# Selective scan of an audio tower: GpSimd weighs two states in one operation, and makes a fourth state's drive

## The chip, the cores and the metric

The kernel runs on one core of a Trainium2 chip, as one launch. The metric is the device time of that launch in microseconds (us). Engines go by the profile's names: PE is TensorE, DVE is VectorE, ACT is ScalarE, POOL is GpSimd, and SP is the queue that issues the DMAs.

## The reference, cut to what matters

The whole program is an audio tower: a tokenizer, a Mamba block, a small mixture of experts, an attention block and a wide mixture of experts. The change touches only the selective scan in the Mamba block. For 64 sequences of 248 positions, 256 channels and 16 states per channel, it is:

```python
def step(h, inp):
    dt_t, B_t, C_t, u_t = inp
    dA = jnp.exp(dt_t[..., None] * A)
    h = dA * h + (dt_t * u_t)[..., None] * B_t[:, None, :]
    y = jnp.einsum('bds,bs->bd', h, C_t)
    return (h, y)
...
y = jnp.swapaxes(ys, 0, 1) + D_param * u
y = y * _silu(z)
```

The product `dt * u * B` is called the drive of a state below, `exp(dt * A)` its decay, and `h * C` its part of y.

## The kernel before

**Tiling.** Stages run one after the other, each in a scope of its own; `scan` is the third. It takes the sequences two at a time, so there are 32 pairs. The 256 channels lie on 128 partitions in two halves (KH = 2), and the two sequences of a pair lie along the free axis (PAIR = 496 columns). One operation on both halves has 128x992 elements, one on a single half 128x496. The 16 states of a pair follow one another.

**One state n of a pair** goes through five engines:
- SP loads the state's B and C rows (`rates`), broadcast over the partitions, into `bc[n % 8]`: `load_rates`, L837 for the states whose drive PE makes (C alone) and L841 for the others.
- The drive is made by DVE (L1064, from `dtu_ps` and `bc`), or by POOL (L1127, states 5, 9, 13), or by PE (L938, states 7, 10, 12, 15). DVE makes the drive of state n+1 ahead of the scan of state n.
- ACT computes the decay (L989) into one PSUM bank for each half, so it waits until the scan of the state before has read that half.
- DVE runs the scan, one instruction for each half (L1086), into `state[n % 4]`.
- POOL multiplies the state by C (`weigh`, L1137) into `part[n % 4]`, and PE adds that to `y_ps` by matmuls with the identity (`add_up`, L893).

**Between pairs.** After the scan of state 2 of the next pair, DVE reads the finished `y_ps` and gates it (`gate`, L1092). For that it waits until PE has added all 16 parts of the pair before, and only after it do the drive of state 4 and the scan of state 3 follow. POOL multiplies dt by u for the next pair (L1113) after it has weighed state 8.

**POOL's order in a pair**, before: w0, d5, w1, w2, w3, w4, d9, w5, w6, w7, w8, the product L1113, d13, w9, ..., w15, where w is a weighing and d a drive.

**SP's order in a pair.** `refill(n)` waits until state n is weighed and then loads the rows of state n+8 into the place that became free. All DMAs of the stage stand in this one queue:

```python
def pair(t, s):
    for n in range(EARLY + 2):
        refill(t, s, n)
    if not is_job(t, s, 0):
        sp.wait_ge(gated_ready, number(t, s))
        if not is_job(t, s, PAIRS - 1):
            load(*job_after(t, s))
            load_columns(*job_after(t, s))
        store(*job_before(t, s))
    for n in range(EARLY + 2, STATES):
        refill(t, s, n)
```

With EARLY = 3 the refills 0 to 4 come first, then `load` (the next pair's inputs, 1488 KB, L823), `load_columns` (eight small DMAs of B as columns, by the helper line L200), `store` (two DMAs, L200), and then refills 5 to 15. Refill 5 brings the rows of state 13.

**Order on PE.** Behind the addition of states 1, 4, 6 and 8 PE makes the drives of states 7, 10, 12 and 15.

Of the kernel before, what the change touches and what calls it, by code (L numbers as in the profile page):

```python
# [748 lines left out]
def scan(nc, io, spill, rates, mixed, ident):  # L749
# [7 lines left out]
    DEPTH = 4  # L757
    RING = 8
    POOL_DRIVES = (5, 9, 13)
# [9 lines left out]
    with Scope(nc, "scan") as sc:  # L769
# [7 lines left out]
        bc = [sc.sb(f"bc{r}", [P, 2, PAIR]) for r in range(RING)]  # L777
        drive = [sc.sb(f"drive{r}", [P, KH, PAIR]) for r in range(DEPTH)]
        pdrive = [sc.sb(f"pdrive{r}", [P, KH, PAIR]) for r in range(2)]
        state = [sc.sb(f"state{r}", [P, KH, PAIR]) for r in range(DEPTH)]  # L780
        part = [sc.sb(f"part{r}", [P, KH, PAIR]) for r in range(DEPTH)]
# [32 lines left out]
        with nc.Block() as block:  # L814
            @block.sync
            def _(sp):
# [17 lines left out]
                def load_rates(t, s, n):  # L834

                    if n in PE_DRIVES:
                        sp.dma_start(bc[n % RING][:, 1, :],  # L837
                                     rates[bass.ds(number(t, s), 1), n, 1, :].broadcast_to([P, PAIR])
                                     ).then_inc(bc_in[n % RING], 16)
                        return  # L840
                    sp.dma_start(bc[n % RING][:, :, :].rearrange("p x c -> p (x c)"),  # L841
                                 rates[bass.ds(number(t, s), 1), n:n + 1].rearrange("a n x c -> (a n) (x c)")
                                 .broadcast_to([P, 2 * PAIR])).then_inc(bc_in[n % RING], 16)
# [41 lines left out]
            def _(pe):  # L885
# [3 lines left out]
                def add_up(t, s, n):  # L889

                    pe.wait_ge(parted, number(t, s) * STATES + n + 1)
                    for k in halves:
                        last = pe.matmul(y_ps[:, k, 0:PAIR], ident[:, :], part[n % DEPTH][:, k, :], start=False,  # L893
                                         stop=(n == STATES - 1), skip_group_check=True)
                    last.then_inc(summed, 1)
# [148 lines left out]
            def _(dve):  # L1044
# [13 lines left out]
                def make_drive(t, s, n):  # L1058

                    if n not in DVE_DRIVES:  # L1060
# [3 lines left out]
                    dve.tensor_tensor(drive[n % DEPTH][:, :, :], dtu_ps[:, :, 0:PAIR],  # L1064
                                      over_tiles(bc[n % RING][:, 0, :], KH), ALU.mult).then_inc(driven, 1)

                def run(t, s, n):
# [5 lines left out]
                    elif n in PE_DRIVES:  # L1073
                        source = shared_ps
                    else:
                        dve.wait_ge(driven, number(t, s) * NDVE + DVE_DRIVES.index(n) + 1)
                        source = drive[n % DEPTH]
                    if n >= DEPTH or not is_job(t, s, 0):

                        dve.wait_ge(parted, count - DEPTH + 1)  # L1080
                    for k in halves:
# [4 lines left out]
                        dve.tensor_tensor_scan(state[n % DEPTH][:, k, :], factor[:, 0:PAIR], source[:, k, 0:PAIR], 0.0,  # L1086
# [22 lines left out]
            def _(pool):  # L1109
# [6 lines left out]
                def make_drive(t, s, n):  # L1116
# [10 lines left out]
                    pool.tensor_tensor(pdrive[at % 2][:, :, :], dtu[s][:, :, :], over_tiles(bc[n % RING][:, 0, :], KH),  # L1127
                                       ALU.mult).then_inc(pool_driven, 1)

                def weigh(t, s, n):  # L1130
                    count = number(t, s) * STATES + n
                    pool.wait_ge(bc_in[n % RING], laps(t, s, n))
                    pool.wait_ge(scanned, (count + 1) * KH + KH)
                    if n >= DEPTH or not is_job(t, s, 0):

                        pool.wait_ge(summed, count - DEPTH + 1)
                    pool.tensor_tensor(part[n % DEPTH][:, :, :], state[n % DEPTH][:, :, :],  # L1137
                                       over_tiles(bc[n % RING][:, 1, :], KH), ALU.mult).then_inc(parted, 1)

                def pair(t, s):  # L1140
                    for n in range(STATES):
                        if n + LEAD in POOL_DRIVES:
                            make_drive(t, s, n + LEAD)
# [1504 lines left out]
```

## Time and profile before

| | us |
|---|---|
| median of three runs | 3730.3 |
| lowest and highest run | 3727.5, 3730.33 |
| profiled execution, its own time | 3720.45 |
| its span from the first to the last instruction | 3718.6 |

In the page of the profile, part 1 gives each engine's busy time over the whole span, and part 5 the costliest groups of instructions: busy time and mean of one, then the idle time just before them and what ended it. The timeline of one engine lists instructions in order of time, merged where the same kind follows itself: start, length of the merged stretch, and at the end how many there are. Two neighbouring instructions of one engine overlap a little in the records, so the time that one costs is read from start to start. The table by stretches gives busy time for each engine and the granted TensorE clock (PEclk, 1.00 is 2.4 GHz, 0.50 is 1.2 GHz).

### The profile page before, as it was taken

What the parts mean: (1) busy time and instruction counts of PE and PEld (TensorE: products, weight loads), DVE (VectorE), ACT (ScalarE), POOL (GpSimd) and SP (SyncE); (2) the same over time, 40 slices, a digit from 0 to 9 for tenths busy, and PEclk for the clock granted to TensorE, in tenths of its full rate; (3) what the DMA queues carried; (4) which work ended last, traced back from release to release, by engine and by line L of the source; (5) the groups of instructions that cost most, each with busy time, mean ns of one, the idle gap of its engine ahead of it and who ended that gap; (6) DMA issues with size and microseconds to landing.
All of it is one profiled execution on the core that took longest, in us unless ns stands there. A gap on an engine that the chain in (4) does not pass through costs nothing. (4 is left out here: it accounts for less than half of the span.)

```text
span 3718.6 us, 71471 instructions
## 1 busy us (share of the span) xinstructions
PE 3242.4 (87%) x20426; PEld 1975.1 (53%) x20426; DVE 2709.5 (73%) x3850; ACT 1902.9 (51%) x3820; POOL 2168.1 (58%) x1311
## 2 busy tenths in 40 slices
PE   8969985888888888888888685999898985999999
PEld 4445543454554454454445474566576864555555
DVE  2459986999999999999999587344454236656565
ACT  2237764666666666666666463444343543334343
POOL 2237776999999999999999553222221112222222
PEclk9979987999999999999999895999898985999999
DMA  2224445666665656666666341100100113333332
GB/s 83 77 98 170 173 169 178 188 191 187 189 190 188 192 190 188 190 188 187 189 190 190 91 108 48 26 25 25 30 26 23 44 50 67 78 71 72 72 71 59
DMA packets 274493, 443.43 MB, mean 119 GB/s; under 512 B 123256, under 2 KB 206568, under 8 KB 266216
## 3 DMA queue, kind: packets, MB, share of 16 engines
q1 hardware_dynamic: 274408, 442.37, 39.7%
q8 instruction: 44, 0.72, 0.1%
q14 instruction: 41, 0.34, 0.0%
HBM read 358.44 MB, written 79.74 MB: 118 GB/s over the span
## 5 line engine op out<-in xcount | busy, mean ns | idle before, releaser
L1137 POOL TENSOR_TENSOR scan.part<-scan.state,scan.bc 128x992 f32<-128x992 f32 x512 | 1156.3, 2299 | 55.3 <-DVE scan.state L1086 27.6
L893 PE MATMUL scan.y_ps<-scan.part,keep.ident 128*128 128x496 f32 x2048 | 987.4, 622 | 65.9 <-POOL scan.part L1137 65.5
L989 ACT ACTIVATE scan.decay_ps<-scan.ins,scan.a_neg 128x494 f32<-128x494 f32 x768 | 513.1, 673 | 450.5 <-DVE scan.state L1086 450.4
L893 PEld LDWEIGHTS scan.y_ps<-scan.part,keep.ident 128*128 128x128 f32 x2048 | 387.3, 203 | 554.1 <-issue 345.3
L1086 DVE TENSOR_TENSOR_SCAN scan.state<-scan.decay_ps,scan.drive 128x496 f32<-128x496 f32 x576 | 645.3, 1164 | 9.0 <-ACT scan.decay_ps L989 9.0
L2572 POOL TENSOR_TENSOR moe2.accT<-moe2.accT,moe2.wy 128x256 f32<-128x256 f32 x217 | 157.1, 724 | 442.0 <-DVE moe2.wy L2539 442.0
L2496 ACT ACTIVATE moe2.hid<-moe2.hid_ps,moe2.b 128x256 f32<-128x256 f32 x496 | 207.8, 470 | 341.9 <-PE moe2.hid_ps L2445 341.9
L2528 DVE TENSOR_SCALAR moe2.hid<-moe2.hid_ps,moe2.b 128x256 f32<-128x256 f32 x496 | 217.2, 479 | 189.6 <-PE moe2.hid_ps L2445 189.5
L1064 DVE TENSOR_TENSOR scan.drive<-scan.dtu_ps,scan.bc 128x992 f32<-128x992 f32 x288 | 334.8, 1163 | 8.1 <-ACT scan.dtu_ps L974 7.9
L938 PEld LDWEIGHTS scan.shared_ps<-scan.diag,scan.dtuT 124*128 124x128 f32 x2048 | 250.6, 193 | 79.0 <-issue 76.9
L2445 PE MATMUL moe2.hid_ps<-moe2.now,moe2.w 64*128 64x256 f32 x1984 | 283.7, 405 | 5.4 <-ACT moe2.now L2509 5.4
L1086 DVE TENSOR_TENSOR_SCAN scan.state<-scan.decay_sb,scan.shared_ps 128x496 f32<-128x496 f32 x256 | 287.3, 1161 | 0.0
L2456 PE MATMUL moe2.y_ps<-moe2.hid,moe2.w 128*64 128x256 f32 x1984 | 270.0, 393 | 8.2 <-DVE moe2.hid L2528 8.2
L938 PE MATMUL scan.shared_ps<-scan.diag,scan.dtuT 124*128 124x124 f32 x2048 | 254.6, 277 | 14.4 <-DVE scan.state L1086 14.3
L1086 DVE TENSOR_TENSOR_SCAN scan.state<-scan.decay_ps,scan.pdrive 128x496 f32<-128x496 f32 x192 | 216.3, 1166 | 21.8 <-POOL scan.part L1137 21.8
L2445 PEld LDWEIGHTS moe2.hid_ps<-moe2.now,moe2.w 64*128 64x128 f32 x1984 | 172.6, 187 | 104.2 <-issue 89.1
L1127 POOL TENSOR_TENSOR scan.pdrive<-scan.dtu,scan.bc 128x992 f32<-128x992 f32 x96 | 220.5, 2297 | 6.3 <-POOL scan.dtu L1113 5.9
L2456 PEld LDWEIGHTS moe2.y_ps<-moe2.hid,moe2.w 128*64 128x64 f32 x1984 | 120.9, 136 | 127.2 <-issue 91.1
L908 PE MATMUL scan.shared_ps<-scan.half_out,scan.gated 128*124 128x64 f32 x512 | 92.7, 359 | 104.7 <-ACT scan.dtuT L995 103.3
L1878 ACT ACTIVATE moe1.a_sb<-moe1.a_ps,moe1.b 128x256 f32<-128x256 f32 x248 | 104.0, 470 | 152.9 <-PE moe1.a_ps L1818 152.9
L989 ACT ACTIVATE scan.decay_sb<-scan.ins,scan.a_neg 128x494 f32<-128x494 f32 x256 | 169.0, 696 | 15.7 <-DVE scan.state L1086 11.9
L1004 ACT ACTIVATE scan.diag<-keep.ident,scan.bT 124x124 f32<-124x124 f32 x512 | 159.9, 383 | 8.9 <-DMA scan.bT<-rates 8.9
(284 smaller groups left out, 5234.4 us busy)
## 6 DMA issues: line engine op xcount, KB each, us to landing
scan.bc<-rates SPq DMA_DIRECT2D x384, 496.0 KB, 4.4
scan.ins<-spill SPq DMA_DIRECT2D x32, 1488.0 KB, 8.0
spill<-min.kept SPq DMA_DIRECT2D x32, 992.0 KB
scan.bc<-rates SPq DMA_DIRECT2D x128, 248.0 KB, 3.7
moe2.gates<-spread SPq DMA_DIRECT2D x62, 512.0 KB, 6.2
spill<-min.steps SPq DMA_DIRECT2D x32, 496.0 KB
tok.xt<-xT SPq DMA_DIRECT2D x16, 512.0 KB, 4.4
min.x<-turned.normT SPq DMA_DIRECT2D x32, 124.0 KB, 2.4
```

Of the source, the lines that this page charges most:

```text
L893: last = pe.matmul(y_ps[:, k, 0:PAIR], ident[:, :], part[n % DEPTH][:, k, :], start=False, stop=(n == STATES - 1), skip_group_check=True)
L938: last = pe.matmul(shared_ps[:, k, q * HALF:(q + 1) * HALF], dtuT[0:HALF, k, q, :], diag[j][0:HALF, q, :], start=True, stop=True)
L989: act.activation((kept_decay if n in PE_DRIVES else decay)[k][:, :, 1:L], dt[:, :, 1:L], ACT.Exp, scale=a_neg[:, k, n:n + 1]).then_inc(dec ...
L1004: act.activation(diag[j][0:HALF, q, :], ident[0:HALF, 0:HALF], ACT.Copy, scale=bT[s][0:HALF, j, q:q + 1]).then_inc(laid, 1)
L1064: dve.tensor_tensor(drive[n % DEPTH][:, :, :], dtu_ps[:, :, 0:PAIR], over_tiles(bc[n % RING][:, 0, :], KH), ALU.mult).then_inc(driven, 1)
L1086: dve.tensor_tensor_scan(state[n % DEPTH][:, k, :], factor[:, 0:PAIR], source[:, k, 0:PAIR], 0.0, ALU.mult, ALU.add).then_inc(scanned, 1)
L1127: pool.tensor_tensor(pdrive[at % 2][:, :, :], dtu[s][:, :, :], over_tiles(bc[n % RING][:, 0, :], KH), ALU.mult).then_inc(pool_driven, 1)
L1137: pool.tensor_tensor(part[n % DEPTH][:, :, :], state[n % DEPTH][:, :, :], over_tiles(bc[n % RING][:, 1, :], KH), ALU.mult).then_inc(parted, 1)
L2445: last = pe.matmul(hid_ps[e % 2][a][:, k * COLS:(k + 1) * COLS], w1[rows[a], at:at + P], now[s][rows[a], :], start=True, stop=True, skip_g ...
L2456: last = pe.matmul(y_ps[e % 2][a * D:(a + 1) * D, 0:COLS], w2[:, e, k, :], hid[e % 2][k][:, a, :], start=(k == 0), stop=(k == KE - 1))
L2496: last = act.activation(hid[e % 2][k][:, 0, :], hid_ps[e % 2][0][:, k * COLS:(k + 1) * COLS], ACT.Relu, bias=b1[:, e, k:k + 1])
L2528: last = dve.tensor_scalar(hid[e % 2][k][:, 1, :], hid_ps[e % 2][1][:, k * COLS:(k + 1) * COLS], b1[:, e, k:k + 1], 0.0, ALU.add, ALU.max)
```

## The change

- POOL weighs states n and n+1 (n even) in one operation of 128 x 2 x 2 x 496 elements, which waits for both scans and both `bc` places, and raises `parted` by 2. There are 8 such operations in a pair instead of 16.
- `state` and `part` become one tile each with eight places; `bc` becomes one tile with its eight places. DVE's scan of state n waits until state n-6 is weighed (`LAG = 6`; before, state n-4). `drive` keeps four places.
- The drive of state 11 moves from DVE to POOL (`POOL_DRIVES`). POOL's order becomes: d5, w0+1, w2+3, d9, w4+5, d11, w6+7, d13, w8+9, the product L1113, w10+11, w12+13, w14+15.
- SP's `refill` and `pair`, PE's and ACT's orders and DVE's gate are not edited.

```diff
-    DEPTH = 4
+    DEPTH, LAG, DRIVES = 8, 6, 4
     RING = 8
-    POOL_DRIVES = (5, 9, 13)
+    POOL_DRIVES = (5, 9, 11, 13)
...
-        bc = [sc.sb(f"bc{r}", [P, 2, PAIR]) for r in range(RING)]
-        drive = [sc.sb(f"drive{r}", [P, KH, PAIR]) for r in range(DEPTH)]
+        bc = sc.sb("bc", [P, RING, 2, PAIR])
+        drive = [sc.sb(f"drive{r}", [P, KH, PAIR]) for r in range(DRIVES)]
...
-        state = [sc.sb(f"state{r}", [P, KH, PAIR]) for r in range(DEPTH)]
-        part = [sc.sb(f"part{r}", [P, KH, PAIR]) for r in range(DEPTH)]
+        state = sc.sb("state", [P, DEPTH, KH, PAIR])
+        part = sc.sb("part", [P, DEPTH, KH, PAIR])
...
-                    if n >= DEPTH or not is_job(t, s, 0):
-
-                        dve.wait_ge(parted, count - DEPTH + 1)
+                    if n >= LAG or not is_job(t, s, 0):
+
+                        dve.wait_ge(parted, count - LAG + 1)
...
                 def weigh(t, s, n):
+
                     count = number(t, s) * STATES + n
-                    pool.wait_ge(bc_in[n % RING], laps(t, s, n))
-                    pool.wait_ge(scanned, (count + 1) * KH + KH)
+                    for one in (n, n + 1):
+                        pool.wait_ge(bc_in[one % RING], laps(t, s, one))
+                    pool.wait_ge(scanned, (count + 2) * KH + KH)
                     if n >= DEPTH or not is_job(t, s, 0):
 
-                        pool.wait_ge(summed, count - DEPTH + 1)
-                    pool.tensor_tensor(part[n % DEPTH][:, :, :], state[n % DEPTH][:, :, :],
-                                       over_tiles(bc[n % RING][:, 1, :], KH), ALU.mult).then_inc(parted, 1)
+                        pool.wait_ge(summed, count - DEPTH + 2)
+                    of, ring = n % DEPTH, n % RING
+                    rate = bc[:, ring:ring + 2, 1, :].unsqueeze(2).broadcast_to([P, 2, KH, PAIR])
+                    pool.tensor_tensor(part[:, of:of + 2, :, :], state[:, of:of + 2, :, :], rate,
+                                       ALU.mult).then_inc(parted, 2)
 
                 def pair(t, s):
-                    for n in range(STATES):
-                        if n + LEAD in POOL_DRIVES:
-                            make_drive(t, s, n + LEAD)
+                    for n in range(0, STATES, 2):
+                        if n + 1 + LEAD in POOL_DRIVES:
+                            make_drive(t, s, n + 1 + LEAD)
                         weigh(t, s, n)
```

## Rows read from the trace of the kernel before

**Rows 1.** Page, part 1: busy us of each engine over the span.
```profile
PE 3242.4 (87%) x20426; PEld 1975.1 (53%) x20426; DVE 2709.5 (73%) x3850; ACT 1902.9 (51%) x3820; POOL 2168.1 (58%) x1311
```

**Rows 2.** Table by stretches, from the first gate to the last but one: 30 pairs.
```profile
core 0: us, PE busy (x) PEld busy (x) DVE busy (x) ACT busy (x) POOL busy (x), PEclk, DMA share, GB/s
642.17:2034.92 1392.75, 1233.13 (x4560) 693.75 (x4560) 1370.82 (x1261) 875.36 (x1650) 1349.03 (x601) 0.94 0.61 189
```

**Rows 3.** Timeline of DVE: gates (L1092) and the scans beside them.
```profile
598.80 3.34 DVE L1086 TENSOR_TENSOR_SCAN scan.state<-scan.decay_ps,scan.drive 128x496 f32<-128x496 f32 x3
...
642.17 1.15 DVE L1092 TENSOR_TENSOR scan.gated<-scan.ins,scan.y_ps 128x992 f32<-128x992 f32 x1
...
1524.19 1.16 DVE L1092 TENSOR_TENSOR scan.gated<-scan.ins,scan.y_ps 128x992 f32<-128x992 f32 x1
...
1526.38 4.42 DVE L1086 TENSOR_TENSOR_SCAN scan.state<-scan.decay_ps,scan.drive 128x496 f32<-128x496 f32 x4
...
2034.92 1.16 DVE L1092 TENSOR_TENSOR scan.gated<-scan.ins,scan.y_ps 128x992 f32<-128x992 f32 x1
...
2077.41 1.19 DVE L1092 TENSOR_TENSOR scan.gated<-scan.ins,scan.y_ps 128x992 f32<-128x992 f32 x1 [7.73 <-PE scan.y_ps L893]
```

**Rows 4.** Timeline of POOL: one pair, and the last stretch of the stage.
```profile
1524.41 9.24 POOL L1137 TENSOR_TENSOR scan.part<-scan.state,scan.bc 128x992 f32<-128x992 f32 x4
1533.61 2.30 POOL L1127 TENSOR_TENSOR scan.pdrive<-scan.dtu,scan.bc 128x992 f32<-128x992 f32 x1
1535.86 9.04 POOL L1137 TENSOR_TENSOR scan.part<-scan.state,scan.bc 128x992 f32<-128x992 f32 x4
1544.84 2.31 POOL L1113 TENSOR_TENSOR scan.dtu<-scan.ins 128x992 f32<-128x992 f32 x1
1547.68 2.29 POOL L1127 TENSOR_TENSOR scan.pdrive<-scan.dtu,scan.bc 128x992 f32<-128x992 f32 x1 [0.53 <-POOL scan.dtu L1113]
1549.92 18.02 POOL L1137 TENSOR_TENSOR scan.part<-scan.state,scan.bc 128x992 f32<-128x992 f32 x8
...
2059.62 15.76 POOL L1137 TENSOR_TENSOR scan.part<-scan.state,scan.bc 128x992 f32<-128x992 f32 x7
```

**Rows 5.** Timeline of SP: refill 4 to refill 5 of one pair, then of another.
```profile
1533.89 0.33 SPq L837 DMA_DIRECT2D scan.bc<-rates  x1
1534.48 0.33 SPq L823 DMA_DIRECT2D scan.ins<-spill  x1
1535.02 6.48 SPq L200 DMA_DIRECT2D scan.bT<-rates  x8
1541.74 0.90 SPq L200 DMA_DIRECT2D mixed<-scan.out_sb  x2
1543.06 1.42 SPq L841 DMA_DIRECT2D scan.bc<-rates  x2
...
1766.78 0.33 SPq L837 DMA_DIRECT2D scan.bc<-rates  x1
...
1776.69 1.07 SPq L841 DMA_DIRECT2D scan.bc<-rates  x2
```

**Rows 6.** Instructions of line L841: from the issue of a DMA to its landing.
```profile
DMA to landing us min/median/max: 3.3/4.4/12.1
```

**Rows 7.** Page, part 5: POOL's and DVE's groups.
```profile
L1137 POOL TENSOR_TENSOR scan.part<-scan.state,scan.bc 128x992 f32<-128x992 f32 x512 | 1156.3, 2299 | 55.3 <-DVE scan.state L1086 27.6
...
L2572 POOL TENSOR_TENSOR moe2.accT<-moe2.accT,moe2.wy 128x256 f32<-128x256 f32 x217 | 157.1, 724 | 442.0 <-DVE moe2.wy L2539 442.0
```

**Rows 8.** Groups of instructions by line, POOL: a stage behind the scan.
```profile
L1371 POOL TENSOR_TENSOR mout.x<-mout.mix,mout.xn 124x512 f32<-124x512 f32 x16 | 20.3, 1269 | 32.0 <-DMA mout.mix<-mixed 22.4 <-DVE mout.norm_cen L75 9.6
```

**Rows 9.** Timeline of PE: additions of two states and of one, at either clock.
```profile
1482.48 5.90 PE L893 MATMUL scan.y_ps<-scan.part,keep.ident 128*128 128x496 f32 x8
...
2053.80 3.50 PE L893 MATMUL scan.y_ps<-scan.part,keep.ident 128*128 128x496 f32 x8
...
2075.44 1.93 PE L893 MATMUL scan.y_ps<-scan.part,keep.ident 128*128 128x496 f32 x4 [0.31 <-POOL scan.part L1137]
```

**Rows 10.** Table by stretches: TensorE's clock around the gate at 1477.80.
```profile
1475.00:1476.00 1.00, 1.00 (x8) 0.71 (x7) 1.00 (x2) 0.33 (x1) 1.00 (x2) 1.00 0.79 185
...
1481.00:1482.00 1.00, 1.00 (x7) 1.00 (x7) 1.00 (x2) 0.68 (x1) 1.00 (x1) 0.50 0.37 83
...
1490.00:1491.00 1.00, 1.00 (x5) 0.55 (x4) 1.00 (x2) 1.00 (x4) 1.00 (x2) 1.00 1.16 173
```

More of the change, by code:

```diff
@@ L836, in load_rates @@
                     if n in PE_DRIVES:
-                        sp.dma_start(bc[n % RING][:, 1, :],
+                        sp.dma_start(bc[:, n % RING, 1, :],
                                      rates[bass.ds(number(t, s), 1), n, 1, :].broadcast_to([P, PAIR])
@@ L840, in load_rates @@
                         return
[L841 removed]
+                    sp.dma_start(bc[:, n % RING, :, :].rearrange("p x c -> p (x c)"),
                                  rates[bass.ds(number(t, s), 1), n:n + 1].rearrange("a n x c -> (a n) (x c)")
@@ L892, in add_up @@
                     for k in halves:
-                        last = pe.matmul(y_ps[:, k, 0:PAIR], ident[:, :], part[n % DEPTH][:, k, :], start=False,
+                        last = pe.matmul(y_ps[:, k, 0:PAIR], ident[:, :], part[:, n % DEPTH, k, :], start=False,
                                          stop=(n == STATES - 1), skip_group_check=True)
@@ L1063, in make_drive @@
                     dve.wait_ge(bc_in[n % RING], laps(t, s, n))
-                    dve.tensor_tensor(drive[n % DEPTH][:, :, :], dtu_ps[:, :, 0:PAIR],
-                                      over_tiles(bc[n % RING][:, 0, :], KH), ALU.mult).then_inc(driven, 1)
+                    dve.tensor_tensor(drive[n % DRIVES][:, :, :], dtu_ps[:, :, 0:PAIR],
+                                      over_tiles(bc[:, n % RING, 0, :], KH), ALU.mult).then_inc(driven, 1)
                 def run(t, s, n):
@@ L1076, in run @@
                         dve.wait_ge(driven, number(t, s) * NDVE + DVE_DRIVES.index(n) + 1)
-                        source = drive[n % DEPTH]
-                    if n >= DEPTH or not is_job(t, s, 0):
-                        dve.wait_ge(parted, count - DEPTH + 1)
+                        source = drive[n % DRIVES]
+                    if n >= LAG or not is_job(t, s, 0):
+                        dve.wait_ge(parted, count - LAG + 1)
                     for k in halves:
@@ L1085, in run @@
                         factor = decay_sb[k] if n in PE_DRIVES else decay_ps[k]
-                        dve.tensor_tensor_scan(state[n % DEPTH][:, k, :], factor[:, 0:PAIR], source[:, k, 0:PAIR], 0.0,
+                        dve.tensor_tensor_scan(state[:, n % DEPTH, k, :], factor[:, 0:PAIR], source[:, k, 0:PAIR], 0.0,
                                                ALU.mult, ALU.add).then_inc(scanned, 1)
@@ L1126, in make_drive @@
                         pool.wait_ge(scanned, ((number(t, s) - 1) * STATES + POOL_DRIVES[before] + 1) * KH + KH)
-                    pool.tensor_tensor(pdrive[at % 2][:, :, :], dtu[s][:, :, :], over_tiles(bc[n % RING][:, 0, :], KH),
+                    pool.tensor_tensor(pdrive[at % 2][:, :, :], dtu[s][:, :, :], over_tiles(bc[:, n % RING, 0, :], KH),
                                        ALU.mult).then_inc(pool_driven, 1)
```

## The prediction

> **What bounds the kernel now.** I read the busy shares first: over the whole span PE is the busiest engine [rows 1], but that is an average over stages. The gates of DVE mark the pairs of the scan: the first stands at 642.17 and the thirty-first at 2034.92, so 30 pairs take 1392.75 us, 46.4 us each [rows 2, 3]. In that stretch DVE is busy for 1370.82 us (98%) and POOL for 1349.03 (97%), PE for 1233.13 [rows 2]. So two engines are full at once, and the change takes work from one and gives it to the other. Four scans on end take 4.42 us, the record of one is about 1.16, so one costs (4.42 - 1.16) / 3 = 1.09 from start to start; gate and one drive lie between 1524.19 and 1526.38, again 1.09 each [rows 3]. A pair has 32 scans, 9 drives and a gate: 42 x 1.085 = 45.6 us. The missing 0.8 comes from POOL. Eight weighings on end take 18.02 us, so one costs (18.02 - 2.30) / 7 = 2.246 [rows 4]; POOL has 20 such operations in a pair, 44.9 us.
>
> The view that decides is the timeline of SP beside that of POOL. Refill 4 is issued at 1533.89, 0.24 after the four weighings (states 1 to 4) end at 1533.65 [rows 4, 5]. Then come the next pair's inputs, the eight columns, which hold SP for 6.48 us, and the two stores, and refill 5 leaves at 1543.06, 9.17 later [rows 5]. It brings the rows for state 13, whose drive POOL starts at 1547.68, 4.62 after the issue and 0.53 after POOL was free [rows 4, 5]. The row puts this wait down to POOL's own product, which was done; what landed then is the DMA, whose median to landing is 4.4 [rows 6]. So already now refill 5 arrives just when POOL asks for it. The same issue-to-issue distance at 1766.78 is 9.91 [rows 5], the longest of the 30 pairs; their mean is 9.2.
>
> **The parts of the change.**
> Fewer, longer weighings. No row has POOL at 1984 columns. The means at 256, 512 and 992 columns are 0.724, 1.269 and 2.299 us [rows 7, 8], so a column costs (2.299 - 1.269) / 480 = 2.146 ns and the fixed part is 0.17 us. The long operation would take 2.299 + 992 x 2.146 ns = 4.43 us in the record and 4.37 from start to start. Bounds: 4.49 if nothing is saved (2 x 2.246), and below by 2 x 2.246 less the whole fixed part, 4.32. I take 4.37: the three sizes lie on one line. The saving is 8 x 0.12 = 1 us of POOL a pair.
> The Trainium skill, GPSIMD Engine Reference, section 3.1, has a tensor_tensor of 2048 fp32 columns at 4497 ns. By that the long weighing would be about 4.36 us, an estimate from that page, and my sum would be lower by some 12 us; no run here shows that size yet.
>
> The fourth drive. It takes 1.085 us of 45.6 from DVE and puts 2.245 on POOL. If each engine merely had to finish its work, DVE would need 44.5 a pair and POOL 8 x 4.37 + 5 x 2.245 = 46.2, so even that view leaves 0.2 us a pair at most: POOL becomes the fuller one.
>
> The deeper buffers. DVE may run six states ahead. This costs nothing itself; it gives no time either, because the gate after state 2 still needs all 16 parts of the pair before, which holds DVE to three states past the last one weighed.
>
> The path from gate to gate. Let G be the start of a gate. The four scans behind it are of states 3 and 4; state 3 ends at G + 2.19 + 2.17 + 0.08 = G + 4.45 [rows 3]. Weighing 2+3 cannot start before that. Before, everything up to state 2 was weighed without regard to it, which is why this loop had room. POOL then does: 2+3 until G + 8.8, drive 9, 4+5, drive 11, 6+7, drive 13, 8+9, the product, 10+11, 12+13, 14+15: seven long and four short, 7 x 4.37 + 4 x 2.245 = 39.6. PE must add both states of the last one: the row of two states is 3.50, of one 1.93, and between POOL's last end (2059.62 + 15.76 = 2075.38) and the gate at 2077.41 lie 2.03 for one, so 2.03 + 1.57 = 3.6 for two [rows 3, 4, 9]. Sum 4.45 + 39.6 + 0.06 + 3.6 = 47.7: without any other wait the loop is 1.3 us a pair longer than now.
>
> SP's refills. This is the larger term. Refill 4 now waits for the weighing 4+5, where it waited for state 4 alone. POOL finishes 4+5 at G + 4.45 + 4.37 + 2.245 + 4.37 + 0.06 = G + 15.5; before, state 4 ended at 1533.65 = G + 9.5 (after w1 to w4, which did not wait for the scan of 5) [rows 3, 4]. Two refills now fall due together, and the second of each burst leaves some 0.6 us after the first, as 1533.89 to 1534.48 is [rows 5]. POOL does drive 5 and 0+1 right behind 14+15, whose end is G - 3.6, and drive 5 too waits about 1 us for the second row of a burst, so 0+1 ends about G - 3.6 + 1 + 6.6 = G + 4.0. Refill 1 goes out behind it and lands (0.24 + 0.6 + 4.4, [rows 6]) at G + 9.3, where POOL asks for it for drive 9 at G + 8.8. That is a wait of 0 to 1.2; I take 0.5. So refill 4 leaves at G + 16.2, refill 5 9.2 later at G + 25.4, and its rows land 4.3 later (between the 3.3 of [rows 6] and 4.62 of the pair shown) at G + 29.7. POOL has finished 6+7 at about G + 22.6 and stands still for some 7 us, with all later weighings and SP's refills behind it. From drive 13 on: 2 x 2.245 + 4 x 4.37 + 0.06 = 22.0, then PE's 3.6. The period is 29.7 + 22.0 + 3.6 = **55.3 us** against 46.4, 8.9 more.
>
> What hides beside it. DVE meets the lag wait in front of state 14 (needs 8+9, about G + 36.3), then has state 14, 15, 0, 1 and 2 with their four drives, 14 x 1.085 = 15.2, until G + 51.5, under the 55.3. PE makes drive 12 only behind addition 6, G + 25 or so, which delays scan 12 by about 2 us, also under that. The next pair's inputs leave at G + 16.8 and are needed at G + 36: hidden.
>
> The ends. The first pair has no loads between its refills: state 3 is scanned by 598.80 + 2.25 = 601.05 [rows 3], so its gate comes at 601.05 + 39.6 + 0.06 + 3.6 = 644.4 instead of 642.17, +2.2. The last pair has only the stores there and no product: 4.45 + 0.5 + 39.6 - 2.2 + 0.06 + 3.6 = 46.0 against 2077.41 - 2034.92 = 42.5 [rows 3], +3.5. Other stages are untouched.
>
> **Sum.** 30 x (55.3 - 46.4) = 267, plus 5.7, is +272 us. The profiled execution took 3720.45, so 3993; the median of the runs is 9.85 above it, so 4003 by the median, 7.3% slower.
>
> **Rivals.**
> A, refills are no limit. SP's 9.2 us are mostly the wait inside the column DMAs (6.48 for eight), and these share the queue with large transfers [rows 5]. With the refills spaced otherwise it could shrink. Only if refill 4 to 5 took under about 2.5 us would drive 13 find its rows (7 us less stall), and then the loop of 47.7 stands: 3730.3 + 30 x 1.3 + 5 = 3775. Against it: the distance was 8.8 to 9.9 in all 30 pairs. A partial form is a distance of 7.5: 50 us less than my sum.
> B, the clock. PE stood still for about 3 us around the gate at 1477.80 and the granted clock then went from 1.00 (2.4 GHz) to 0.50 (1.2 GHz) and back to 1.00 by 1490 [rows 10]; at the lower level two states took 5.90 instead of 3.50 [rows 9]. The new stall leaves PE idle for 7 us or more, so the clock will fall near G + 36. If it is still down at the last addition, each pair is 2.4 to 3 us longer: 4003 + 30 x 3 = 4093. Against it: 15 us of nearly full work come between.
> C, the other side: DVE sets the pace. It would need 41 x 1.085 = 44.5 us a pair, 3730.3 - 30 x 1.9 = 3673. The point at which it decides: seven long weighings and four short ones must fit into 44.5 - 4.45 - 3.66 = 36.4, so a long one may cost 3.9 at most, and refill 5 must leave by G + 16, ahead of the columns. Against it: the three sizes on a line, and SP's order, which is not edited.
>
> **How the numbers follow.** Forecast 0.76, A 0.09 (another 0.02 at no change, if the long weighing comes near 4.2 too), B 0.08, C 0.05. The range: below by a distance of 8 us (-36), no wait at drive 9 (-15) and a quicker landing (-25): 3925. Above by 4.49 for each of six long weighings (+22), a wait of 1.2 at drive 9 (+21), and most of B: 4100. A and C stay outside. About 0.2% is what a measurement of this kernel can tell from no change; faster 0.05, same 0.03, slower 0.92.
>
> **What would show it.** Right: gates 55 us apart in the middle of the scan; POOL idle for about 7 us before its drive L1127 of state 13 and DVE waiting on POOL; refill 4 at G + 16 and refill 5 some 9 us behind it; the long weighing at 4.4 us; DVE busy near 80% in the scan; PE's clock at 0.50 after POOL's stall. Wrong: gates 47 to 48 us apart (A), the lower clock at the last addition (B), DVE still 98% busy (C), or a long weighing far from 4.4.

## The result, and the profile after

The changed kernel takes 4026.9 us (median of four runs, 4023.0 to 4030.8) against 3728.9 for the kernel before (median of four, 3724.6 to 3730.3; the 3730.3 of the table ahead is the median of three of them): a ratio of 1.080, 95% interval 1.0785 to 1.082. The forecast was 4003, range 3925 to 4100. The profiled execution has a span of 4020.8 us.

The page of the changed kernel, part 1 (busy us of each engine), and from part 5 the groups of the scan (busy, mean ns of one, then the idle time before them and what ended it):

```profile
PE 3282.2 (82%) x20426; PEld 1995.0 (50%) x20426; DVE 2685.5 (67%) x3818; ACT 1898.4 (47%) x3820; POOL 2204.4 (55%) x1087
...
L893 PE MATMUL scan.y_ps<-scan.part,keep.ident 128*128 128x496 f32 x2048 | 1032.8, 649 | 404.9 <-POOL scan.part L1141 404.1
L1141 POOL TENSOR_TENSOR scan.part<-scan.state,scan.bc 128x1984 f32<-128x1984 f32 x256 | 1120.4, 4390 | 22.1 <-DVE scan.state L1086 21.6
...
L1127 POOL TENSOR_TENSOR scan.pdrive<-scan.dtu,scan.bc 128x992 f32<-128x992 f32 x128 | 293.2, 2291 | 304.9 <-DMA scan.bc<-rates 291.2
```

POOL's and DVE's busy times hardly moved against [rows 1]. What is new is idle time: 305 us of POOL in front of its drives, and 291 of them ended by the landing of `bc` rows. The whole loss, 298 us, has about that size.

The table by stretches, from the first gate to the last but one (columns as in [rows 2]):

```profile
643.54:2333.24 1689.70, 1275.81 (x4561) 715.89 (x4560) 1348.44 (x1232) 869.77 (x1650) 1383.67 (x391) 0.87 0.50 156
```

30 pairs take 1689.7 us, 56.3 each, where they took 46.4 [rows 2, 3]. DVE is busy for 80% of it and POOL for 82%.

The timeline of POOL through one pair, whose gate stands at 1487.72 and the next one at 1542.72 (it answers to [rows 4]):

```profile
1485.08 2.30 POOL L1127 TENSOR_TENSOR scan.pdrive<-scan.dtu,scan.bc 128x992 f32<-128x992 f32 x1 [1.30 <-DMA scan.bc<-rates]
1487.32 4.39 POOL L1141 TENSOR_TENSOR scan.part<-scan.state,scan.bc 128x1984 f32<-128x1984 f32 x1
1492.37 4.39 POOL L1141 TENSOR_TENSOR scan.part<-scan.state,scan.bc 128x1984 f32<-128x1984 f32 x1 [0.65 <-DVE scan.state L1086]
1497.19 2.30 POOL L1127 TENSOR_TENSOR scan.pdrive<-scan.dtu,scan.bc 128x992 f32<-128x992 f32 x1 [0.43 <-DMA scan.bc<-rates]
1499.45 4.38 POOL L1141 TENSOR_TENSOR scan.part<-scan.state,scan.bc 128x1984 f32<-128x1984 f32 x1
1503.79 2.29 POOL L1127 TENSOR_TENSOR scan.pdrive<-scan.dtu,scan.bc 128x992 f32<-128x992 f32 x1
1506.04 4.39 POOL L1141 TENSOR_TENSOR scan.part<-scan.state,scan.bc 128x1984 f32<-128x1984 f32 x1
1516.92 2.28 POOL L1127 TENSOR_TENSOR scan.pdrive<-scan.dtu,scan.bc 128x992 f32<-128x992 f32 x1 [6.49 <-DMA scan.bc<-rates]
1519.15 4.36 POOL L1141 TENSOR_TENSOR scan.part<-scan.state,scan.bc 128x1984 f32<-128x1984 f32 x1
1523.47 2.28 POOL L1113 TENSOR_TENSOR scan.dtu<-scan.ins 128x992 f32<-128x992 f32 x1
1525.70 13.09 POOL L1141 TENSOR_TENSOR scan.part<-scan.state,scan.bc 128x1984 f32<-128x1984 f32 x3
```

the gates of that pair on DVE, with the scan ahead of the second:

```profile
1487.72 1.16 DVE L1092 TENSOR_TENSOR scan.gated<-scan.ins,scan.y_ps 128x992 f32<-128x992 f32 x1
...
1540.54 2.26 DVE L1086 TENSOR_TENSOR_SCAN scan.state<-scan.decay_ps,scan.drive 128x496 f32<-128x496 f32 x2
1542.72 1.16 DVE L1092 TENSOR_TENSOR scan.gated<-scan.ins,scan.y_ps 128x992 f32<-128x992 f32 x1
```

and SP's timeline of the same pair (it answers to [rows 5]):

```profile
1504.07 0.33 SPq L837 DMA_DIRECT2D scan.bc<-rates  x1
1504.66 0.33 SPq L823 DMA_DIRECT2D scan.ins<-spill  x1
1505.19 6.22 SPq L200 DMA_DIRECT2D scan.bT<-rates  x8
1511.66 0.90 SPq L200 DMA_DIRECT2D mixed<-scan.out_sb  x2
1512.98 1.07 SPq L841 DMA_DIRECT2D scan.bc<-rates  x2
```

Weighing 4+5 ends at 1503.83, refill 4 leaves 0.24 later, at gate + 16.35; refill 5 leaves 8.91 behind it, at gate + 25.3, and POOL stands still for 6.49 us until drive 13 can start at gate + 29.2. This pair, 55.0 us from gate to gate, is the shortest of the 30. Over all 30 the wait in front of drive 13 is 7.0 us on average, in front of drive 5 it is 1.74 and in front of drive 9 1.16. The mean distance from refill 4 to refill 5 is 9.18, the 9.2 of before: the block is the same, and it now starts 6.4 us later behind the gate (on average at gate + 17.2, where it was at gate + 10.7).

### The profile page after: what moved, and what is told of

The parts are those of the page before. It is cut to its first block and busy times, and to the rows that moved or that the text cites. A ratio compares the mean times of both kernels' runs of the same rounds, so it can differ in the third digit from the quotient of the medians.

```text
span 4020.8 us, 71035 instructions
## 1 busy us (share of the span) xinstructions
PE 3282.2 (82%) x20426; PEld 1995.0 (50%) x20426; DVE 2685.5 (67%) x3818; ACT 1898.4 (47%) x3820; POOL 2204.4 (55%) x1087
## 5 line engine op out<-in xcount | busy, mean ns | idle before, releaser
L893 PE MATMUL scan.y_ps<-scan.part,keep.ident 128*128 128x496 f32 x2048 | 1032.8, 649 | 404.9 <-POOL scan.part L1141 404.1
L1141 POOL TENSOR_TENSOR scan.part<-scan.state,scan.bc 128x1984 f32<-128x1984 f32 x256 | 1120.4, 4390 | 22.1 <-DVE scan.state L1086 21.6
L893 PEld LDWEIGHTS scan.y_ps<-scan.part,keep.ident 128*128 128x128 f32 x2048 | 401.2, 209 | 891.4 <-POOL scan.part L1141 506.7
L1086 DVE TENSOR_TENSOR_SCAN scan.state<-scan.decay_ps,scan.drive 128x496 f32<-128x496 f32 x512 | 574.2, 1166 | 183.4 <-ACT scan.decay_ps L989 183.4
L1127 POOL TENSOR_TENSOR scan.pdrive<-scan.dtu,scan.bc 128x992 f32<-128x992 f32 x128 | 293.2, 2291 | 304.9 <-DMA scan.bc<-rates 291.2
L1064 DVE TENSOR_TENSOR scan.drive<-scan.dtu_ps,scan.bc 128x992 f32<-128x992 f32 x256 | 299.0, 1168 | 93.0 <-DMA scan.bc<-rates 85.5
L938 PEld LDWEIGHTS scan.shared_ps<-scan.diag,scan.dtuT 124*128 124x128 f32 x2048 | 282.0, 213 | 88.5 <-issue 88.3
L1086 DVE TENSOR_TENSOR_SCAN scan.state<-scan.decay_ps,scan.pdrive 128x496 f32<-128x496 f32 x256 | 288.3, 1167 | 2.2 <-POOL scan.pdrive L1127 1.3
L938 PE MATMUL scan.shared_ps<-scan.diag,scan.dtuT 124*128 124x124 f32 x2048 | 276.1, 293 | 2.0 <-ACT scan.out_sb L1020 1.8
L974 ACT ACTIVATE scan.dtu_ps<-scan.dtu 128x496 f32<-128x496 f32 x64 | 35.0, 579 | 406.1 <-POOL scan.dtu L1113 406.1
```

The lines of the kernel that those rows point to most:

```text
L893: last = pe.matmul(y_ps[:, k, 0:PAIR], ident[:, :], part[:, n % DEPTH, k, :], start=False, stop=(n == STATES - 1), skip_group_check=True)
L938: last = pe.matmul(shared_ps[:, k, q * HALF:(q + 1) * HALF], dtuT[0:HALF, k, q, :], diag[j][0:HALF, q, :], start=True, stop=True)
L1064: dve.tensor_tensor(drive[n % DRIVES][:, :, :], dtu_ps[:, :, 0:PAIR], over_tiles(bc[:, n % RING, 0, :], KH), ALU.mult).then_inc(driven, 1)
L1086: dve.tensor_tensor_scan(state[:, n % DEPTH, k, :], factor[:, 0:PAIR], source[:, k, 0:PAIR], 0.0, ALU.mult, ALU.add).then_inc(scanned, 1)
L1141: pool.tensor_tensor(part[:, of:of + 2, :, :], state[:, of:of + 2, :, :], rate, ALU.mult).then_inc(parted, 2)
```

## Experiments

Each kernel was timed against the kernel before on the same chip, whose medians there lie between 3722.5 and 3725.7 us. "Period" is the distance of the gates over the 30 middle pairs, from the trace.

### One part alone: double weighings with three drives

```diff
-    POOL_DRIVES = (5, 9, 11, 13)
+    POOL_DRIVES = (5, 9, 13)
```

> The changed kernel with the drive of state 11 given back to DVE; POOL weighs two states at once as in the changed kernel. Theory (the rows of state 13 set the time): drive 11 lay in front of the stall and only filled it, so the stall in front of drive 13 grows from 7.1 to about 9.3 us and the period stays at 56 us: 4010 to 4035. Rival (POOL has too much work): POOL has 2.25 us a pair less, period 54, time about 3960. Rival (DVE's work counts as well): 1.09 us a pair more on DVE, 4050 or more.

Measured: 4022.8 us, ratio 1.080 (1.078 to 1.081), period 56.4. POOL's timeline of this kernel, at the same place:

```profile
1500.98 8.72 POOL L1141 TENSOR_TENSOR scan.part<-scan.state,scan.bc 128x1984 f32<-128x1984 f32 x2
1518.64 2.27 POOL L1127 TENSOR_TENSOR scan.pdrive<-scan.dtu,scan.bc 128x992 f32<-128x992 f32 x1 [8.94 <-issue]
```

The drive that is gone left its 2.2 us to the wait: 8.94 instead of 6.49 in the pairs shown, 9.2 instead of 7.0 on average. POOL does less, and the loss over the kernel before is the same: 4022.8 - 3725.2 = 297.6 us, where the changed kernel loses 298.0. POOL's amount of work is therefore not what sets the time; the double weighing, together with the deeper buffers that come with it, accounts for the whole loss. (The profile writes "issue" where it has found no releaser; the wait stands at the same place.)

### The other part alone: single weighings with four drives

```diff
-    POOL_DRIVES = (5, 9, 13)
+    POOL_DRIVES = (5, 9, 11, 13)
```

in the kernel before.

> The kernel before with the drive of state 11 moved to POOL, the weighings still one state at a time. Theory (POOL is then the fuller engine and nothing else is lost): 21 operations of 2.246 us are 47.2 us a pair against 46.4, and drive 13 asks for its rows later than before and finds them; time 3729 + 30 x 0.8 to 1.3 = 3753 to 3768. Rival (the fourth drive is what costs the 300 us): above 3900. Rival (DVE's 1.09 us less are gained): period 45.5, about 3700.

Measured: 3763.0 us, ratio 1.0096 (1.008 to 1.011), period 47.8. The wait in front of drive 13 is gone, since POOL asks for it later. The period is POOL's 47.2 us of work plus 0.6 in which it waits for PE in front of weighing 4. So the fourth drive alone costs 38 us here, and nothing in the changed kernel, where it lies in front of a wait.

### One refill moved

```diff
                 def pair(t, s):
-                    for n in range(EARLY + 2):
+                    for n in range(EARLY + 3):
                         refill(t, s, n)
...
-                    for n in range(EARLY + 2, STATES):
+                    for n in range(EARLY + 3, STATES):
                         refill(t, s, n)
```

in the changed kernel: refill 5 in front of the block, which itself stays whole.

> The changed kernel with one refill moved on SP: refill 5 goes in front of the block of input load, columns and stores instead of behind it; the block itself is whole and as long. Theory (the 7 us in front of drive 13 are the place of refill 5 in the queue: the columns in front of it, and, in the kernel with late columns, the large load in front of it): no wait in front of drive 13; the rows of state 14 now come behind the block and DVE waits for them, but less. Period 49 to 50.5 us, 3815 to 3855. Rival (the landing is slow whatever stands in front): above 3900. Rival (refill 6 inherits the whole wait): no change, 4010 or more.

Measured: 3816.0 us, ratio 1.026 (1.024 to 1.027), period 49.4. SP's and POOL's timelines of this kernel:

```profile
1500.99 0.33 SPq L837 DMA_DIRECT2D scan.bc<-rates  x1
1501.65 0.33 SPq L841 DMA_DIRECT2D scan.bc<-rates  x1
1502.24 0.33 SPq L823 DMA_DIRECT2D scan.ins<-spill  x1
1502.77 7.16 SPq L200 DMA_DIRECT2D scan.bT<-rates  x8
```

```profile
1502.96 4.39 POOL L1141 TENSOR_TENSOR scan.part<-scan.state,scan.bc 128x1984 f32<-128x1984 f32 x1
1507.31 2.29 POOL L1127 TENSOR_TENSOR scan.pdrive<-scan.dtu,scan.bc 128x992 f32<-128x992 f32 x1
```

Drive 13 follows its weighing without a gap in every pair. Moving one DMA of 496 KB ahead of eleven others in a queue, with all work and all traffic unchanged, lowers the loss over the kernel before from 4026.9 - 3728.9 = 298 us to 3816.0 - 3722.5 = 93.5: it gives back 204 us, and the period falls by 6.9. This is the run that shows the cause of those 204. What is left of the loss, 93.5 us, is read from waits and not taken apart by a run: POOL waits for rows 1.6 us a pair in front of drive 5 and 0.6 in front of drive 9, and 1.0 for a scan in front of 2+3. The row that now comes behind the block is that of state 14, and DVE waits for it:

```profile
1515.28 1.19 DVE L1064 TENSOR_TENSOR scan.drive<-scan.dtu_ps,scan.bc 128x992 f32<-128x992 f32 x1 [2.74 <-DMA scan.bc<-rates]
```

### The columns and stores later, the large load in place

```diff
                         if not is_job(t, s, PAIRS - 1):
                             load(*job_after(t, s))
-                            load_columns(*job_after(t, s))
-                        store(*job_before(t, s))
-                    for n in range(EARLY + 2, STATES):
+                    for n in range(EARLY + 2, STATES // 2):
+                        refill(t, s, n)
+                    if not is_job(t, s, 0):
+                        if not is_job(t, s, PAIRS - 1):
+                            load_columns(*job_after(t, s))
+                        store(*job_before(t, s))
+                    for n in range(STATES // 2, STATES):
                         refill(t, s, n)
```

> The changed kernel with one edit on SP: the eight column DMAs and the two stores go behind refill 7; the large load of the next inputs stays behind refill 4. Theory (POOL stands still for the rows of state 13, which wait in SP's queue behind the columns): refill 5 leaves about 1 us behind refill 4, the 7 us in front of drive 13 go, the smaller waits for the second row of a burst (drives 5 and 9, about 2.5 to 3.5 us a pair together) stay. Period 56.3 - 7 = 49 to 50 us, time 3800 to 3840. Rival (the queue and the memory are simply full; the rows of state 13 land late wherever they stand in the queue): the stall stays at 5 to 7 us and the time near 4000. Rival (the loop from gate to gate sets the pace anyway): period 47.7 and no wait in front of the drives, 3775.

Measured: 3917.0 us, ratio 1.052 (1.050 to 1.053), period 52.6: outside all three expectations. SP and POOL of this kernel:

```profile
1501.97 0.33 SPq L823 DMA_DIRECT2D scan.ins<-spill  x1
1502.63 5.66 SPq L841 DMA_DIRECT2D scan.bc<-rates  x2
...
1509.17 3.99 SPq L200 DMA_DIRECT2D scan.bT<-rates  x8
```

```profile
1510.62 2.29 POOL L1131 TENSOR_TENSOR scan.pdrive<-scan.dtu,scan.bc 128x992 f32<-128x992 f32 x1 [2.90 <-DMA scan.bc<-rates]
```

Refill 5 leaves at 1502.63, as planned, but its rows let drive 13 start only at 1510.62, 8.0 us later (8.4 on average), where it is 3.9 to 4.7 us in the 30 pairs of the changed kernel. What stands in front of it now is the load of 1488 KB, issued 0.66 earlier. So a row behind the block pays for two things: the time in which SP is held by the columns, and, once these are out of the way, the large transfer itself. Of the 7 us of stall, 2.9 stay in this pair and 3.3 on average.

### The whole block one refill earlier

```diff
-                    for n in range(EARLY + 2):
+                    for n in range(EARLY + 1):
...
-                    for n in range(EARLY + 2, STATES):
+                    for n in range(EARLY + 1, STATES):
```

> The changed kernel with the whole block on SP (inputs, columns, stores) one refill earlier: behind refill 3 instead of refill 4. Theory: the block of 9 us starts when states 2 and 3 are weighed, 6.6 us earlier in POOL's order than now, so refills 4 and 5 leave 9.2 us after refill 3 and the rows of state 13 land about 13.9 us after the weighing 2+3; POOL has 4 + 2 operations (18 us less 4.4) to do until drive 13, so the stall falls from 7.1 to 0.5 to 1.5 us. Time 3810 to 3860. Rival (memory traffic, wherever the block stands): near 4000.

Measured: 3868.4 us (one run), period 51.0. The wait in front of drive 13 is 1.6 us on average, just above the 0.5 to 1.5 expected; the time is 8 us above the range given. Waits of 1.8 and 1.2 us in front of drives 5 and 9 stay as they were.

### The drives asked for later

```diff
-    LEAD = 4
+    LEAD = 2
```

> The changed kernel with LEAD 2 instead of 4, nothing else: POOL makes each of its four drives one double weighing later (5 behind 0+1, 9 behind 4+5, 11 behind 6+7, 13 behind 8+9 and the product). SP is untouched, so the rows come as late as in the changed kernel but are asked for 4.4 to 8.9 us later. Theory (what the changed kernel loses is waits for rows): no wait in front of a drive of more than 0.5 us; what is left is the loop from gate to gate through seven double weighings, 47.7 us, time 3760 to 3775. Rival (POOL's own 46.1 us are the bound then, the loop does not exist): 3715 to 3725. Rival (the rows are late because of memory traffic or because POOL is slower beside it): above 3850.

Measured: 3830.0 us, ratio 1.027 (1.026 to 1.029), period 49.7, between the ranges given. No drive of POOL waits for rows any more. But the period is neither the 47.7 of the loop through the gate nor POOL's own 46.1. DVE now waits for POOL's drives. Its timeline:

```profile
1519.87 2.27 DVE L1086 TENSOR_TENSOR_SCAN scan.state<-scan.decay_ps,scan.pdrive 128x496 f32<-128x496 f32 x2 [1.71 <-POOL scan.pdrive L1127]
...
1526.35 1.19 DVE L1064 TENSOR_TENSOR scan.drive<-scan.dtu_ps,scan.bc 128x992 f32<-128x992 f32 x1 [2.06 <-DMA scan.bc<-rates]
1528.69 2.27 DVE L1086 TENSOR_TENSOR_SCAN scan.state<-scan.decay_ps,scan.pdrive 128x496 f32<-128x496 f32 x2 [1.15 <-POOL scan.pdrive L1127]
```

Scan 11 and scan 13 wait for drives that stand behind double weighings, and POOL in turn waits 3.5 us a pair for scans, because a double weighing cannot start before its second state.

### Late columns with LEAD 2, four drives

```diff
-    LEAD = 4
+    LEAD = 2
...
-                            load_columns(*job_after(t, s))
-                        store(*job_before(t, s))
-                    for n in range(EARLY + 2, STATES):
+                    for n in range(EARLY + 2, STATES // 2):
```

The two removed lines come back behind refill 7, as in the edit of late columns above.

> The same with four drives on POOL. Theory (with four drives the pace is set by a chain through both engines: POOL from the weighing 2+3 to the drive of state 13, 27.5 us in the kernel with LEAD 2, then DVE from scan 13 to the scan of state 3, 20 x 1.085 = 21.7): 49.2 us a pair, so only 0.3 to 0.5 us a pair less than the 49.7 of LEAD 2 alone, 3810 to 3822. Rival (each engine's own sum, or the loop through the gate): 46.1 or 47.7 us, 3716 to 3770.

Measured: 3826.3 us, ratio 1.028 (1.026 to 1.029), period 49.7, unchanged to 0.1. DVE's wait for rows (2.0 us a pair) is gone and its wait for POOL's drives grew from 2.9 to 5.0. That excludes the rows as the limit of this form, and it fits the chain through both engines, which had been worked out from the trace with LEAD 2; the estimate of 49.2 for the chain was 0.5 too short, so the time is 4 us above the range given.

### LEAD 2, three drives

```diff
-    POOL_DRIVES = (5, 9, 11, 13)
+    POOL_DRIVES = (5, 9, 13)
-    LEAD = 4
+    LEAD = 2
```

> The same with drive 11 back on DVE (three drives on POOL). Theory: the loop from gate to gate is 2.25 us shorter, 45.4, below DVE's 42 x 1.085 = 45.6, so DVE sets the pace and the 0.8 us that POOL cost it in the kernel before go: period 45.6 to 46.0, time 3700 to 3715. Rival (a double weighing delays DVE or PE in itself, since states are handed on two at a time): 3740 or more. Rival (no loop; POOL or DVE were never the limit): the same time as with four drives.

Measured: 3784.7 us, ratio 1.016 (1.0145 to 1.017), period 48.4. DVE's only wait in a pair is this one:

```profile
1544.04 1.19 DVE L1064 TENSOR_TENSOR scan.drive<-scan.dtu_ps,scan.bc 128x992 f32<-128x992 f32 x1 [2.71 <-DMA scan.bc<-rates]
```

45.6 us of work and 2.7 of waiting are the whole period. The rows of state 14 come by refill 6, which stands behind the block with refill 5. In the kernel before, DVE had found them in time. The time is 70 us above the range of the theory and inside that of the first rival, a cost of handing on two states at once. POOL waits 3.2 us a pair for scans here, but DVE, at 45.6 + 2.7, never waits for POOL; the rows are the nearer cause, and the next run tests it.

### The same with late columns

```diff
-    POOL_DRIVES = (5, 9, 11, 13)
+    POOL_DRIVES = (5, 9, 13)
-    LEAD = 4
+    LEAD = 2
...
-                    for n in range(EARLY + 2, STATES):
+                    for n in range(EARLY + 2, STATES // 2):
```

The refill range stands for the whole edit of late columns above.

> Double weighings, three drives on POOL, LEAD 2, columns and stores behind refill 7. With LEAD 2 alone DVE was never idle but for 2.7 us a pair in front of the drive of state 14, whose rows come by refill 6 behind the block. Theory: here refill 6 leaves before the columns, that wait goes and DVE alone sets the pace: 42 x 1.085 = 45.6 to 45.8 us a pair, 3698 to 3710, below the kernel before and below its own form with late columns (3717). Rival (the input load in front of refills 5 and 6 keeps 1 us or more of the wait): 3720 to 3740. Rival (the two-at-a-time hand-over costs by itself): 3740 or more.

Measured: 3750.7 us, ratio 1.008 (1.0065 to 1.009), period 47.5. The wait for the rows of state 14 went, and another appeared where it had been:

```profile
1527.53 2.27 DVE L1090 TENSOR_TENSOR_SCAN scan.state<-scan.decay_ps,scan.pdrive 128x496 f32<-128x496 f32 x2 [1.81 <-POOL scan.pdrive L1131]
```

Scan 13 waits for drive 13, which POOL makes behind 8+9 and the product (1525.09 in its timeline). So the theory, DVE alone at 45.6 to 45.8, failed, and the time lies in the range of the last rival: this wait is one for a drive that stands behind a double weighing. No run has LEAD 2 with single weighings, so how much of it the double weighing causes, and how much the place of the drive, stays open. Of all forms with double weighings this is the fastest, and it is still 28 us slower than the kernel before.

### The gate one scan later

```diff
-    LEAD = 4
-    EARLY = 3
+    LEAD = 2
+    EARLY = 4
```

> LEAD 2 and EARLY 4 instead of 3: the gate on DVE comes behind the scan of state 4 instead of state 2 + 1, so the scan of state 3 and with it the weighing 2+3 no longer wait for the gate; SP's block moves behind refill 5 at the same time. Theory (the loop through the gate is the limit of the four-drive form): it goes, and POOL's own 46.1 us a pair are left, 3715 to 3735. Rival (no such loop): no difference from the kernel with LEAD 2 alone. Rival (y_ps comes free one state later and PE, which must add states 0 and 1 before drive 7, falls behind): above 3775.

Measured: 3850.7 us, ratio 1.033 (1.032 to 1.035), period 50.5. Slower than with LEAD 2 alone, by 21 us, and above the 3775 of the last rival: DVE waits 2.4 us a pair for drives of PE in `shared_ps`, which it did not before. With EARLY = 4 the gate stands behind the scan of state 3 (the expectation says state 4), and EARLY also moves SP's block behind refill 5 and, on ACT, the copies that PE's drives and `y_ps` need, by one state. The run cannot tell these apart, nor whether the gate loop would have mattered, since DVE's waits for POOL's drives (2.5 us) were still there; it shows only that moving the gate does not help here.

### Drive 13 and the product rearranged

```diff
-    LEAD = 4
+    DRIVES_AT = {2: 5, 6: 9, 8: 13}
...
-                        if n + 1 + LEAD in POOL_DRIVES:
-                            make_drive(t, s, n + 1 + LEAD)
-                        weigh(t, s, n)
+                        if n in DRIVES_AT:
+                            make_drive(t, s, DRIVES_AT[n])
                         if n == STATES // 2 and not is_job(t, s, PAIRS - 1):
                             step_times_input(*job_after(t, s))
+                        weigh(t, s, n)
```

with three drives, refill 5 in front of the load, and late columns.

> Double weighings with the order around them rearranged: three drives on POOL, drive 5 ahead of the weighing 2+3, drive 9 ahead of 6+7, drive 13 and the product for the next pair ahead of 8+9; on SP refill 5 leaves ahead of the input load, columns and stores behind refill 7. Theory (every wait found so far is one for rows or for drive 13 behind the product, and each is taken away here): DVE alone sets the pace, 42 x 1.085 = 45.6 to 45.9 us a pair against 46.4 in the kernel before; 3697 to 3710, which is 0.3 to 0.7% below the kernel before. Rival (handing states on two at a time costs by itself, through POOL waiting 3.5 us a pair for scans): 3730 or more. Rival (the columns or the input load now strike another row): DVE or POOL show a wait for rows of 1 us or more, 3720 to 3760.

Measured: 3777.9 us, ratio 1.014 (1.0125 to 1.016), period 48.2. The waits that the edit aimed at are gone, but a new one came. SP and DVE:

```profile
1545.72 5.35 SPq L841 DMA_DIRECT2D scan.bc<-rates  x4
```

```profile
1549.65 1.19 DVE L1068 TENSOR_TENSOR scan.drive<-scan.dtu_ps,scan.bc 128x992 f32<-128x992 f32 x1 [1.67 <-DMA scan.bc<-rates]
```

This is the drive of the next pair's state 0, whose rows come by refill 8. It may leave only when 8 and 9 are both weighed, and that weighing now stands behind drive 13 and the product, which itself waits 0.7 us a pair for the next inputs. The last expectation, another row that is late, is right in kind (DVE waits 1.8 us a pair for rows), but 3777.9 is above its 3760. The rival before it, a cost of the hand-over by twos, has time and sign as given (POOL waits 3.5 us a pair for scans); in DVE's own time, though, only 0.5 us a pair are waits for a weighing. It is neither shown nor excluded.

### Late columns in the kernel before

```diff
-                            load_columns(*job_after(t, s))
-                        store(*job_before(t, s))
-                    for n in range(EARLY + 2, STATES):
+                    for n in range(EARLY + 2, STATES // 2):
```

The removed lines come back behind refill 7: the same edit on SP as above, with single weighings and three drives.

> The kernel before with the column DMAs and the stores behind refill 7. Theory: drive 13 waited 0.2 us a pair for its rows, and DVE 0.75 for POOL; refill 5 leaves 8 us earlier, but its rows land behind the large load. Time 0 to 15 us less, 3710 to 3725. Rival (the columns are harmful wherever they stand, their slow issue then holds refills 8 and 9): slower than before, 3740 or more.

Measured: 3717.4 us, ratio 0.998 (0.997 to 0.999), period 46.2. A gain of 8 us, just past what such a measurement can tell. It is the only form tried that beats both kernels, and it has nothing of the change in it.

## Why the prediction was right, and where it missed

**What bounds the kernel now**: right. The view of SP beside POOL, where drive 13 finds its rows with 0.5 us of delay, was the one that decided. The busy shares alone (98% and 97%) would have said that 1.09 us can be moved for a gain.

**The long weighing**: taken as 4.43 in the record and 4.37 from start to start; measured 4.39 and (13.09 - 4.36) / 2 = 4.365. The Trainium skill (GPSIMD Engine Reference, section 3.1) states 4497 ns for an fp32 tensor_tensor of 2048 columns, from which the estimate was 4.36 for the record; the trace agrees within 0.03. The line through three sizes, 4.43, is off by 0.04.

**The fourth drive**: "POOL becomes the fuller one" is shown by the single weighings with four drives, 47.8 us a pair. In the sum of the changed kernel it was a short operation like any other in a fixed order; that it costs nothing there was not said, and the run with three drives showed it (4022.8 against 4026.9).

**SP's refills**: right in place, cause and size: 7 us forecast, 7.0 measured on average. Refill 5 leaves 9.18 behind refill 4 (9.2 forecast). That the queue place and not the traffic does it, and not POOL's load, is shown by the one moved refill (-204 us) and by the three drives.

**The small waits**: mis-sized. The second row of a burst was to cost 1 us at drive 5 and 0.5 at drive 9; they are 1.74 and 1.16.

**The path from gate to gate**: right in its way, 1.0 us short in size. Means of the 30 pairs, in us behind the gate:

| | forecast | measured |
|---|---|---|
| 2+3 starts | 4.45 | 4.75 |
| drive 9 starts | 9.3 | 10.29 |
| refill 4 leaves | 16.2 | 17.16 |
| refill 5 leaves | 25.4 | 26.34 |
| drive 13 starts | 29.7 | 30.52 |
| next gate | 55.3 | 56.32 |

Three terms carry the error. First, 2+3 starts 0.2 behind the end of scan 3 where the sum had nothing for that: at gate + 4.66 in 22 of the 30 pairs. In the other eight POOL comes from its longer wait at drive 5 and starts up to 0.55 later still. So the loop through gate and scan 3 is the one that binds in most pairs, as forecast, but the loop over POOL and SP by way of drive 5 is almost level with it; the 0.5 us that the prediction left POOL in front of 2+3 are 0.3 on average. Second, the wait at drive 9 is 0.66 longer. Third, the gate comes 25.8 behind drive 13 instead of 25.6. Against these stands 0.1 from a quicker landing. The pair shown above lies nearer to the forecast than the means do.

The whole sum is 24 us short by the medians. For the profiled executions it is 30 short (3993 against 4022.97), which is these 1.0 us in 30 pairs. The 9.85 us that were added for the median are 3.9 in the changed kernel, so 6 us of the closeness are luck.

**What hides beside it**: this step failed. I had DVE wait in front of scan 14 for the weighing 8+9, until gate + 36.3. In the pair shown it starts at 1527.50, gate + 39.8, and it is ACT that lets it go:

```profile
1525.78 1.09 ACT L974 ACTIVATE scan.dtu_ps<-scan.dtu 128x496 f32<-128x496 f32 x2 [13.44 <-POOL scan.dtu L1113]
1526.81 1.25 ACT L989 ACTIVATE scan.decay_ps<-scan.ins,scan.a_neg 128x494 f32<-128x494 f32 x2
```

```profile
1527.50 2.27 DVE L1086 TENSOR_TENSOR_SCAN scan.state<-scan.decay_ps,scan.drive 128x496 f32<-128x496 f32 x2 [5.61 <-ACT scan.decay_ps L989]
```

ACT copies the product for the next pair to PSUM (L974) ahead of the decay of state 14; the product stands behind POOL's wait, and so the wait reaches DVE by a way that I had not followed. From there DVE has no pause until the next gate, in this pair and in the 29 others, and the gate itself follows scan 2 without a wait. PE is done a little before it:

```profile
1538.85 3.59 PE L893 MATMUL scan.y_ps<-scan.part,keep.ident 128*128 128x496 f32 x8 [0.75 <-POOL scan.part L1141]
```

Its last addition ends at 1542.44, 3.65 behind POOL's last weighing (3.6 forecast) and 0.28 ahead of the gate; that distance is 0.26 to 0.29 in all 30 pairs. So it is DVE that sets the gate, by way of product, ACT and scan 14, and PE's way is level with it within 0.3 us. The 4 us of cover that the prediction gave to DVE did not exist; by this reckoning it costs those 0.3 us a pair.

**The deeper buffers** were said to give no time. The kernel before had a wait that they end, and neither the prediction nor [rows 4] shows it: weighing 4 needs one of the four places of `part`, which is free when PE has added state 0 of the same pair. POOL waited there in 27 of the 30 pairs, 1.2 us on average, for example:

```profile
1486.24 2.28 POOL L1137 TENSOR_TENSOR scan.part<-scan.state,scan.bc 128x992 f32<-128x992 f32 x1 [1.42 <-PE scan.y_ps L893]
```

With eight places that wait is gone in the changed kernel. POOL's 44.9 us of work, these 1.2 and 0.2 in front of drive 13 are close to the whole period of 46.4. What the deeper buffers would give with single weighings was not run.

**Rivals.** A, refills are no limit: excluded by the moved refill. Its thought that the 9.2 us would shrink with other spacing did not hold, the mean is 9.18. B, the clock: it fell, and came back in time. The table by stretches around the stall:

```profile
1519.00:1520.00 1.00, 0.00 (x0) 0.00 (x0) 1.00 (x2) 0.00 (x0) 1.00 (x2) 0.83 0.00 0
1524.00:1525.00 1.00, 1.00 (x2) 0.40 (x2) 0.00 (x0) 0.00 (x0) 1.00 (x1) 0.50 0.00 0
1527.00:1528.00 1.00, 1.00 (x12) 1.00 (x11) 0.50 (x1) 1.00 (x2) 1.00 (x1) 1.00 0.98 401
1541.00:1542.00 1.00, 1.00 (x4) 0.51 (x3) 1.00 (x2) 0.25 (x1) 1.00 (x1) 1.00 0.92 280
```

After 7.7 us without a matmul PE adds state 8 at 0.50 (1.2 GHz), in 3.36 us instead of 1.93, and is at 1.00 (2.4 GHz) from 1527 to the last addition. The mean granted clock of the stage fell from 0.94 to 0.87; since the last addition ends 0.26 to 0.29 ahead of the gate in all 30 pairs, and DVE has no pause behind scan 14, the lower clock has no part in the time. C, DVE sets the pace: its condition of a long weighing at 3.9 or less is refuted by 4.365.

## What to carry to other kernels

When two steps are merged into one, everything that waited for the first of them waits for the second too; follow each such release, and above all a queue in which a short, urgent transfer stands behind a block that is released by it. Here the merge saved 1 us of POOL's work a pair, and the pair became 9.9 us longer. Before giving work to an engine that is 97% busy, look for what it finds ready with less than a microsecond to spare: those are the places where a merge can bite. And once the first stall is removed, expect the next one close behind: the moved refill, LEAD 2, the late columns on top of it and the last rearrangement each took away the wait that they aimed at, and each uncovered another.

## What the runs showed of the hardware that was not expected

- A `bc` row of 496 KB issued 0.66 us behind the 1488 KB load on the same queue was usable 8.0 us after its issue (1502.63 to 1510.62). The same row issued 8 to 9 us behind that load, with the columns between, was usable after 3.9 to 4.7 us in the 30 pairs of the changed kernel.
- The eight column DMAs hold SP for 6.5 us on average (6.2 to 7.3) when they are issued directly behind that load in the changed kernel, 7.3 in the kernel with one refill moved, and 4.1 us when refills 5 to 7 lie between (3.99 in the pair shown). What stands in front of them, and not the columns alone, sets 2 to 3 us of it.
- A multiplication on POOL with three free dimensions, the middle one broadcast (128 x 2 x 2 x 496), costs no more for a column than the one with two: 4.39 us for 1984 columns, 2.30 for 992.
